# The first adjacency product in blocks beside the counting, on the counts' bytes read as fp8

### Which function is being tuned?

```python
# x 3125 x 128; src, dst 53125 edges, sorted by dst; four GNN blocks, each with a residual and a layernorm
def _gin(x, src, dst, eps, w_a, b_a, g, bt, w_b, b_b):
    agg = jax.ops.segment_sum(x[src], dst, num_segments=N)      # the first one is the product changed here
    return _mlp_bn((1.0 + eps) * x + agg, w_a, b_a, g, bt, w_b, b_b)
h = jax.nn.relu(_gin(x, src, dst, eps1, w1a, b1a, g1, bt1, w1b, b1b))
h = _gin(h, src, dst, eps2, w2a, b2a, g2, bt2, w2b, b2b)
# then: a message block over all edges (50000-node code, 3125 nodes here), three edge layers with
# batch norm over the edges, and two layers agg @ W.T + b with agg = segment_sum(x[src], dst)
```

### What was edited?

The conversion to fp8 goes away. The matrix product reads the int8 bytes of the counts as fp8 (float8e4), in which a byte n from 0 to 15 stands for n/512; the banks are scaled by 512 as they are emptied. The first product is cut into seven blocks of targets with ends at 512, 1024, 1536, 2048, 2432, 2752 and 3200. The steps of a block (three parts and a fourth pass with the identity, each over 25 tiles) are spread over the groups of the counting that come after those that can write to it; those of the last block follow the counting. The fourth pass gives the sums over tiles, which GpSimd made before, and the check for counts over 15 is made on these sums. The branch on the check stands inside the last block's products. VectorE's subtractions for the second and third bf16 part are made ahead of the counting and after its second trip of eight groups. In the setup, groups whose targets start too early for their blocks are marked irregular. The signs of the weights are set after the check. ScalarE's and TensorE's loops over the groups are cut at the points where blocks are emptied, TensorE's being unrolled.

```diff
+BYTES_PER_ONE = 512.0
...
+FIRST_ENDS = (512, 1024, 1536, 2048, 2432, 2752, NP)
+NODES_PER_GROUP = N_NODES * GE / N_EDGES
+FIRST_FROM = [-(-b // NODES_PER_GROUP) + 2 for b in FIRST_ENDS[:-1]] + [NG]
+FIRST_FROM = [int(g) for g in FIRST_FROM]
+FIRST_SPANS = list(zip((0,) + FIRST_ENDS[:-1], FIRST_ENDS))
+N_FIRST = len(FIRST_ENDS)
+def first_steps():
+    last = N_FIRST - 1
+    beside = [[] for _ in range(NG)]
+    for b in range(last):
+        steps = [(b, p, t) for p in (0, 1, 2, None) for t in range(N_TILES)]
+        begin, end = FIRST_FROM[b] + 1, min(FIRST_FROM[b + 1] + 1, NG)
+        for n, step in enumerate(steps):
+            beside[begin + n * (end - begin) // len(steps)].append(step)
+    return beside, [(last, p, t) for p in (None, 0, 1, 2) for t in range(N_TILES)]
...
-                    eng.copy(a0[:, lo:hi], psum[:, b, 0:hi - lo]).then_inc(S["block_a"], 1)
+                    eng.activation(a0[:, lo:hi], psum[:, b, 0:hi - lo], ACT.Identity, scale=BYTES_PER_ONE).then_inc(S["block_a"], 1)
...
+            def first_step(b, p, t):
+                lo, hi = FIRST_SPANS[b]
+                if p is None:
+                    if t == 0 and b:
+                        pe.wait_ge(S["deg_sum"], b)
+                    mm = pe.matmul(psum[:, 6, 0:hi - lo], ident_h[:, :], adj[:, t, lo:hi], start=(t == 0),
+                                   stop=(t == N_TILES - 1))
+                    if t == N_TILES - 1:
+                        mm.then_inc(S["lane_mm"], 1)
+                else:
+                    if t == 0:
+                        pe.wait_ge(S["part_cast"], 2 * p + 2)
+                        if p == 0 and b > 1:
+                            pe.wait_ge(S["block_a"], b - 1)
+                    mm = pe.matmul(psum[:, 4 + b % 2, 0:hi - lo], parts[p][:, t, :], adj[:, t, lo:hi],
+                                   start=(p == 0 and t == 0), stop=(p == 2 and t == N_TILES - 1))
+                    if p == 2 and t == N_TILES - 1:
+                        mm.then_inc(S["block_mm"], 1)
+            for g in range(NG):
+                slot = g % KEY_SLOTS
+                pe.wait_ge(S["key_oh"], T["key_oh"] + g + 1)
+                pe.nop(nofuse=True)
+                pe.wait_ge(S["lane_oh"], T["lane_oh"] + g + 1)
+                for k in range(2):
+                    pe.wait_ge(S["adj_add"], T["adj_add"] + 2 * g + k - 3)
+                    for c in range(2):
+                        mm = pe.matmul(banks[:, 2 * (g % 2) + k, 0:ADJ_COLS], lane_ring[:, slot, 2 * k + c, :],
+                                       key_ring[slot][:, 2 * k + c, :], start=(c == 0), stop=(c == 1))
+                    mm.then_inc(S["adj_mm"], 1)
+                for n, (b, p, t) in enumerate(BESIDE[g]):
+                    if n == 0 or (p, t) == (0, 0):
+                        pe.wait_ge(S["adj_add"], T["adj_add"] + 2 * FIRST_FROM[b])
+                    first_step(b, p, t)
...
-            dense(first=True, of=(0, ASK_AT))
+            pe.wait_ge(S["adj_add"], T["adj_add"])
+            for b, p, t in BEHIND[:ASK_AT]:
+                first_step(b, p, t)
             pe.wait_ge(S["bad_lane"], 1)
             pe.matmul(x_ps[:, 0:1], ones[:, :], small[:, 14:15], start=True, stop=True).then_inc(S["bad_mm"], 1)
-            dense(first=True, of=(ASK_AT, KNOW_AT))
+            for b, p, t in BEHIND[ASK_AT:KNOW_AT]:
+                first_step(b, p, t)
             pe.wait_ge(S["irregular_set"], 1)
             gather_again = pe.value_load(irregular[0:1, 0:1], min_val=0, max_val=4 * NG + 1)
             with pe.If(gather_again > 0):
-                dense(first=True, of=(KNOW_AT, 3 * N_TILES))
+                for b, p, t in BEHIND[KNOW_AT:]:
+                    first_step(b, p, t)
                 pe.wait_ge(S["again_ready"], T["again_ready"] + 1)
                 gathered(True)
             with pe.Else():
-                dense(first=True, of=(KNOW_AT, 3 * N_TILES))
-            count_again(T)
+                for b, p, t in BEHIND[KNOW_AT:]:
+                    first_step(b, p, t)
+            count_again(T, True)
...
+            def count_trips(lo, hi):
+                with dve.Fori(lo, hi) as i:
+                    for j in range(UNROLL):
+                        g = i * UNROLL + j
+                        dve.wait_ge(S["adj_mm"], T["adj_mm"] + 2 * (g + 1) - 2 * KEY_SLOTS)
+                        for c in range(GC):
+                            last = dve.tensor_scalar(key_ring[j % KEY_SLOTS][:, c, :], key_no,
+                                                     key[:, bass.ds(g * GC + c, 1)], None, ALU.is_equal)
+                        last.then_inc(S["key_oh"], 1)
+                        if j:
+                            add_counts(g - 1, j - 1)
...
+            take_rest(1, xN)
+            count_trips(0, 2)
+            take_rest(2, rest)
+            count_trips(2, TRIPS)
+            count_first(T)
             dve.wait_ge(S["adj_mm"], T["adj_mm"])
-            dve.wait_ge(S["adj_add"], T["adj_add"])
-            mine = [t for t in range(N_TILES) if CONV[t] == "d"]
-            for n, t in enumerate(mine):
-                if n == 2:
-                    take_rest(1, xN)
-                if n == 6:
-                    take_rest(2, rest)
-                dve.tensor_copy(adj[:, t, :], counts[:, t, :], saturate=False).then_inc(S["conv_d"], 1)
-            dve.wait_ge(S["part_cast"], T["part_cast"] + 6)
-            dve.wait_ge(S["conv_a"], CONV.count("a"))
-            dve.wait_ge(S["conv_d"], CONV.count("d"))
-            for t in range(N_TILES):
-                if CHECK[t] == "d":
-                    dve.wait_ge(v.sem, v.n)
-                    v.did(dve.tensor_scalar(check_out_d, adj[:, t, :], MAX_COUNT + 0.5, 0.0, ALU.is_gt, ALU.add,
-                                            accum_out=over_sum[:, t:t + 1]))
+            for n, (lo, hi) in enumerate(((0, FIRST_ENDS[-2]), (FIRST_ENDS[-2], NP))):
+                dve.wait_ge(S["deg_sum"], N_FIRST - 1 + n)
+                dve.wait_ge(v.sem, v.did(dve.tensor_scalar(check_out[:, lo:hi], deg_lane[:, lo:hi], MAX_COUNT + 0.5, 0.0,
+                                                           ALU.is_le, ALU.add, accum_out=over_sum[:, n:n + 1])))
+            dve.wait_ge(v.sem, v.did(dve.tensor_tensor(small[:, 14:15], over_sum[:, 0:1], over_sum[:, 1:2], ALU.add)))
+            dve.tensor_scalar(small[:, 14:15], small[:, 14:15], NP - 0.5, None, ALU.is_lt).then_inc(S["bad_lane"], 1)
+            dve.wait_ge(S["bad_mm"], 1)
+            dve.tensor_tensor(irregular[:, :], x_ps[0:1, 0:1], small[0:1, 12:13], ALU.add).then_inc(S["irregular_set"], 1)
+            dve.wait_ge(S["irregular_set"], 1)
...
+            def lane_trips(lo, hi):
+                with act.Fori(lo, hi) as i:
...
-                act.activation(adj[:, t, :], counts[:, t, :], ACT.Identity, saturate=False).then_inc(S["conv_a"], 1)
-            act.wait_ge(S["conv_a"], len(mine))
-            act.wait_ge(S["conv_d"], N_TILES - len(mine))
-            for n, t in enumerate(t for t in range(N_TILES) if CHECK[t] == "a"):
-                act.wait_ge(S["count_bad"], n)
-                act.activation(check_out, adj[:, t, :], ACT.Relu, bias=eps_c[:, 1:2], accum_out=over_sum[:, t:t + 1]
-                               ).then_inc(S["count_bad"], 1)
-            dense_out(act, T)
+            def first_lanes(b):
+                lo, hi = FIRST_SPANS[b]
+                act.wait_ge(S["lane_mm"], b + 1)
+                act.activation(deg_lane[:, lo:hi], psum[:, 6, 0:hi - lo], ACT.Identity, scale=BYTES_PER_ONE).then_inc(S["deg_sum"], 1)
+            def first_out(b):
+                lo, hi = FIRST_SPANS[b]
+                act.wait_ge(S["block_mm"], T["block_mm"] + b + 1)
+                act.activation(a0[:, lo:hi], psum[:, 4 + b % 2, 0:hi - lo], ACT.Identity, scale=BYTES_PER_ONE).then_inc(S["block_a"], 1)
+            at_trip = [TRIPS if b >= N_FIRST - 2 else
+                       max(g for g in range(NG) if any(s[0] == b for s in BESIDE[g])) // UNROLL + 1 for b in range(N_FIRST)]
+            begin = 0
+            for trip in sorted({1, 3, TRIPS} | set(at_trip)):
+                lane_trips(begin, trip)
+                begin = trip
+                if trip in (1, 3):
+                    cast_rest(1 if trip == 1 else 2)
+                for b in range(N_FIRST):
+                    if at_trip[b] == trip:
+                        for leave in ((first_out, first_lanes) if b < N_FIRST - 1 else (first_lanes, first_out)):
+                            leave(b)
...
-            def add_lanes(tiles):
-                for t in tiles:
-                    pool.wait_ge(S["deg_sum"], t + 1)
-                    pool.tensor_tensor(deg_lane[:, :], deg_lane[:, :], adj[:, t, :], ALU.add).then_inc(S["deg_sum"], 1)
-            pool.wait_ge(S["conv_a"], CONV.count("a"))
-            pool.wait_ge(S["conv_d"], CONV.count("d"))
-            pool.memset(deg_lane[:, :], 0.0).then_inc(S["deg_sum"], 1)
-            add_lanes(range(DEG_FIRST))
```

(112 more changed lines are left out.)

10 lines of the change are left out of this document (3 added, 7 removed).

### What does the profiler show before the change?

How to read it: one execution, slowest core, us unless ns; L and a number is a source line. 1 busy time by engine, 2 the same in 40 slices (tenths; PEclk the granted TensorE clock), 3 DMA queues, 4 the chain that set the end, 5 groups by cost and what they waited for, 6 DMA issues and landing times.

```text
span 3803.4 us, 57302 instructions
## 1 busy us (share of the span) xinstructions
PE 2628.6 (69%) x12415; PEld 1637.7 (43%) x12415; DVE 2124.3 (56%) x2965; ACT 1574.8 (41%) x3332; POOL 2157.1 (57%) x2027
## 2 busy tenths in 40 slices
PE   4667795766767456556898655558975555599796
PEld 1112343555654334444564434445644343355343
DVE  8887785444442644444794444448934444497212
ACT  5778513333332233333573333336723333376111
POOL 1001671777774177777684777776747777676000
PEclk8557898688677776777798777778987777799898
DMA  2001101755552288887595888866858888588100
GB/s 70 0 0 43 67 1 47 206 169 168 165 167 63 95 263 263 262 263 243 195 327 179 262 262 259 265 220 238 313 181 262 261 263 262 184 286 299 54 1 17
DMA packets 271499, 679.45 MB, mean 179 GB/s; under 512 B 48481, under 2 KB 81174, under 8 KB 270006
## 3 DMA queue, kind: packets, MB, share of 16 engines
q1 hardware_dynamic: 155574, 332.76, 26.5%
q0 software_dynamic: 73216, 190.95, 17.3%
q10 hardware_dynamic: 42624, 154.70, 10.9%
HBM read 502.27 MB, written 175.94 MB: 178 GB/s over the span
## 4 chain that ended last, share of the span: by engine, by line
POOL 32%; PE 29%; issue 15%; DVE 9%; DMA 6%; DVEq 3%; ACT 3%; POOLq 1%; ACTq 0%; SPq 0%
POOL tN L382 17%; POOL region L382 16%; PE psum L458 9%; PE psum L629 8%; PE psum L472 5%; PE psum L505 3%; DMA region<-tab,idx_ring 3%; DVEq L913 2%; DMA tN<-tab,idx_ring 1%; DVE acc L1223 1%; DVE acc L926 1%; PE psum L565 1%; ACT psum L1492 1%; ACT region L1346 1%; DMA region<-tabs,idx_ring 1%
## 5 line engine op out<-in xcount | busy, mean ns | idle before, releaser
L773 PE MATMUL psum<-w_all,region 128*128 128x256 f32 x2496 | 897.8, 526 | 646.6 <-ACT region L1478 625.9
L773 PEld LDWEIGHTS psum<-w_all,region 128*128 128x128 f32 x2496 | 632.9, 265 | 910.9 <-issue 713.6
L382 POOL DMA_INDIRECT region<-tab,idx_ring x624 | 590.0, 946 | 386.9 <-issue 375.9
L382 POOL DMA_INDIRECT tN<-tab,idx_ring x624 | 589.9, 945 | 190.1 <-issue 183.4
L1645 POOL TENSOR_TENSOR region<-node_no,dst_rel 128x256 f32<-128x256 f32 x312 | 400.2, 1283 | 145.2 <-ACT region L1522 123.4
L1231 DVE TENSOR_TENSOR tN<-tN,psum 128x1024 f32<-128x1024 f32 x156 | 190.5, 1221 | 408.9 <-DMA tN<-tab,idx_ring 390.9
L1231 DVE TENSOR_TENSOR region<-region,psum 128x1024 f32<-128x1024 f32 x156 | 190.5, 1221 | 386.6 <-DMA region<-tab,idx_ring 359.6
L1223 DVE TENSOR_TENSOR acc<-acc,psum 128x1024 f32<-128x1024 f32 x312 | 379.2, 1215 | 46.2 <-ACT psum L1492 46.1
L1492 ACT ACTIVATE psum<-region 128x1024 f32<-128x1024 f32 x156 | 160.2, 1027 | 445.1 <-DVE acc L1223 284.6
L1492 ACT ACTIVATE psum<-tN 128x1024 f32<-128x1024 f32 x156 | 160.2, 1027 | 404.2 <-DVE acc L1223 404.2
L629 PE MATMUL psum<-region,acc 128*128 128x512 fp8e4 (+1 forms) x1400 | 280.2, 364 | 37.3 <-ACT acc L1386 25.8
(11 more groups left out here) (267 smaller groups left out, 4010.2 us busy)
## 6 DMA issues: line engine op xcount, KB each, us to landing
region<-e_t SPq DMA_DIRECT2D x416, 256.0 KB
pre_dram<-region ACTq DMA_DIRECT2D x144, 512.0 KB, 3.8
pre_dram<-tN ACTq DMA_DIRECT2D x144, 512.0 KB, 3.9
region<-pre_dram SPq DMA_DIRECT2D x144, 512.0 KB, 5.0
tN<-pre_dram SPq DMA_DIRECT2D x144, 512.0 KB, 5.0
tA<-dst_row SPq DMA_DIRECT2D x78, 256.0 KB
adj_kept<-region SPq DMA_DIRECT2D x5, 2000.0 KB, 15.1
region<-adj_kept SPq DMA_DIRECT2D x5, 2000.0 KB, 15.8
```

The costliest lines, as they stand in the source:

```text
L382: pool.indirect_dma_start(m_ring[j][:, c, at:at + width], None, table[:, :], bass.IndirectOffsetOnAxis(ap=idx_at(j, k)[:, c:c + 1], axis=0 ...
L773: mm = pe.matmul(banks[:, 2 * (j % 2) + c // 2, (c % 2) * 256:(c % 2) * 256 + 256], e_ring[:, j % E_SLOTS, c * D:(c + 1) * D], W(f"ee{l}") ...
```

### What were the times without the change?

| | |
|---|---|
| measured time, median of 3 | 3797.03 us |
| profiled execution, its own time | 3804.76 us |
| its span | 3803.4 us |
| TensorE busy | 2628.6 us (69%) |
| TensorE weight loads | 1637.7 us (43%) |
| VectorE busy | 2124.3 us (56%) |
| ScalarE busy | 1574.8 us (41%) |
| GpSimd busy | 2157.1 us (57%) |
| mean granted TensorE clock | 0.799 |

### What was expected?

The prediction took 36 to 457 us as serial: counting paced by VectorE, then 134 us wholly on the path. Cutting 134 to 23 us gains 111, less 15 is 96; 3797 - 96 is about 3700 us, range 3680 to 3730.

### Faster or slower?

The edit saved 2.3% of the run time.

The changed kernel takes 3713.24 us (median of 4 runs, 3708.07 to 3715.49), the kernel before in the same rounds 3797.0 us (3795.98 to 3803.85). The ratio is 0.9774, with a 95% interval of 0.9757 to 0.9791: faster by 84 us, where about 97 were forecast.

A forecast was written before the change was run, and what follows sets the result against it.

The forecast's parts named there:

- That VectorE's counting would take the product under it: Counting, 36 to 323 us: VectorE sets the pace, busy 243.61 of 287 us, so six of seven blocks fit under it.
- all that goes against it: In the counting: VectorE's subtractions, hand-overs at trip ends and steps run before the clock rises, 15 us together.
- the subtractions: VectorE's four subtractions of 1.9 us move into the counting, 7 us in all.
- the added matmuls: In the counting, some added steps run before the clock rises and hold VectorE up: 5 us.
- hand-overs where loops end: Hand-overs at trip ends in the counting cost some 3 us.
- TensorE's load in the counting: 600 added steps at 115 us and 416 counting products at about 87 us: 202 us, fitting under 287 above clock 0.70.
- That the clock would rise: Beside the counting, the fuller TensorE should be granted more than 0.62, as it had 0.90 in the stretch behind.
- The slower outcome of 3825 us: Clock stays low beside the counting: counting takes 407 us, last block 38 us, time about 3825 us; chance of slower 0.04.
- the tail behind the counting: Last block about 19 us, branch stops, check's hand-over and last emptying about 4 us: 23 us in place of 134.
- 96 us net: Whole kernel: a gain of 111 us behind the counting less 15 us against it.

### Why was the prediction right on the gain and too high by 13 us?

**The main cause.** The kernel went from 3797.0 to 3713.2 us because 600 of the 700 matmuls of the first product now run on a TensorE that stood partly idle while VectorE counted. What comes between the counting and the GIN (the network's first block) shrank from 134 to 30.5 us. With the same 600 matmuls put back behind the counting, and everything else of the change kept, the kernel took 1.0049 times the time of before, where the change takes 0.9774. So the overlap is worth about 104 us (108 by the traces), and the dropped conversions, checks and slowed weight signs bring no net gain without it: in their place stand a fourth pass over the matrix for the column sums and, in the counting, VectorE's subtractions. With the product serial again the counting ended 9.6 us later than before, and the stretch behind it was 142 us in place of 134.

**That VectorE's counting would take the product under it** held. The end of the counting moved from 323.0 to 336.0 us, and 15 us had been forecast for all that goes against it. By the traces: 1.2 us of setup, 3.5 us for each of the two pairs of subtractions, 4.0 us more idle time ahead of VectorE's adds into the counts, and 0.8 us not placed. The forecast had 7 us for the subtractions, 5 for the added matmuls and 3 for hand-overs where loops end; the kernel without matmuls beside the counting puts 3.4 us on the matmuls, and no trace shows the 3 us of hand-overs as such. TensorE's load in the counting had been summed to 202 us and was 237.7. The 600 added steps came as forecast, at 115 us, but the counting's own 416 matmuls took 122 us and not 87, 0.29 us each. It fitted into the 300 us all the same.

**That the clock would rise** held: the mean granted clock in the counting went from 0.62 to 0.89, and in the middle of it to 0.97. With the 600 matmuls put behind the counting it was 0.64, so it rose by them. The slower outcome of 3825 us rested on the lower clock staying. Only in the 58 us from 34 us on, ahead of most of the added matmuls, was the mean low, at 0.65.

**The step that failed** is the tail behind the counting, sized at 23 us: 19 for the last block's 100 steps, 0.5 us for each of two stops at the branch where the check for counts over 15 decides, 3 for the rest. It took 30.5 us. The branch had been priced at its cost before, 0.52 us, but that cost was so small because the spill of the counts to HBM was over by then and 28 products were in TensorE's queue. In the changed kernel the spill starts when the counting ends and fills the DMA engines at 430 GB/s, and only 10 products cover the branch. TensorE then stood for 7.33 us, and 16 products behind it ran at 1.2 GHz, 0.37 us each, which cost another 3 us. Issuing the spill after the last block took 4.4 us off the stop; placing 28 products ahead of the branch took off 2.4 us; both together left 0.59 us, the lower clock behind the stop disappeared, and the kernel took 3699.9 us where the unedited change took 3714.2 us on the same chip. Of these 14 us, 9.3 lie ahead of the GIN's sum; the cause of the other 5 is open. In the kernel before, with its spill moved to its branch, the same 4.4 us appeared (0.52 to 4.88 us), and that kernel became 0.2% slower.

**What is delayed there.** While TensorE stands behind the branch with the spill out of the way, the only transfers in the trace are three packets of instructions, 0.03 MB. With the spill there are three again, and the first shows 6.4 us after the start of the products in front of the branch, where it shows after 2.0 us without the spill. These 4.4 us are the whole of the spill's part, as TensorE goes on 1.5 to 1.7 us behind the last of them in both. VectorE stood at its own branch 4.15 us longer with the spill too (5.87 and 1.72 us). So what the spill delays is the loading of instructions. Which packet holds TensorE's own code the traces do not say, so that it waits for its code at the branch's target is read from these times and not measured by itself. The Trainium skill says that such a wait exists ("Runtime: NRT & Kernel Launch", Instruction fetch mechanics): an engine's sequencer fetches instructions ahead in order by DMA, and a taken branch to code outside what it holds has to wait for a fetch. These traces agree, with 2.95 us of stop on idle DMA engines and 7.33 us on full ones. The Trainium skill ("DMA: Bandwidth & Descriptors", Queues, rings and completion order) also says that a DMA engine takes turns between its queues by whole packets, so that an instruction packet would wait for a packet of the spill. One such wait is too short for the 4.4 us, if its packets are those of the profile: 221 packets on 16 engines in 7.3 us are some 0.5 us each, an estimate. How the rest comes about stays open.

**The rest of the distance.** The forecast had 96 us net, the traces show 90.3, and the medians 83.8. The tail's 7.5 us explain the first difference, less 2 us that the counting did better than feared. The last 6.5 us go with the profiled execution of before, which was 7.7 us above its median; no trace shows where the others were shorter.

### What carries over to other kernels?

When work is put beside a stage whose pace another engine sets, add up the guest engine's busy time at the higher clock and see that it fits; the clock followed the work here, and 600 matmuls cost the stage 3.4 us. A shortened path also brings together what used to be apart: look for every bulk transfer that is released at the moment the stage ends, and for the branches, loads and tables that come within its duration (here 28 us of spill and a branch 10 us in). The branch was cheap only under cover and with free DMA engines: keep enough issued work ahead of one, and let large stores that nobody waits for start behind it.

### What did the runs show of the hardware?

- The branch at the check cost between 0.5 and 7.3 us of stopped TensorE, by two things that add up: 4.4 us when the DMA engines were full (in either kernel, and 4.2 us on VectorE), and 2.4 us when 10 matmuls of 448 columns (1.9 us) and not 28 (5.3 us) stood between the question to the check and the branch.
- The stop came back at 7.33 us in a second round, in which the kernel before took 3801.7 us and not 3797.0.
- With 10 MB of spill on the DMA engines, the instruction packets at the branch came 4.4 us later than without it.
- Stops of 7.33, 4.95 and 2.95 us were each followed by products at the lower clock of 1.2 GHz. Behind one of 2.67 us, in the kernel with the whole product behind the counting, and one of 0.59 us the clock stayed at 2.4 GHz.
- The six sign products of 128x256 f32 on VectorE took 5134 ns each while GpSimd added tiles of 3200 f16 values, and 420 ns each with GpSimd idle.
- TensorE reads int8 counts as fp8 at the same pace as converted ones, 196 ns for 448 columns against 194 ns for 457 on average before; a converted tile had cost ScalarE 2.86 us.
